# Native fp32 scores, rotary halves swapped by transfers, and a new order in the second attention

## The diff under test

- In the second attention the rotated queries and keys stay fp32, and one native fp32 product makes the scores in place of three passes; the splits of `c_qkT` are gone.
- For heads 1 to 15 two transfers per query or key write the swapped halves of `c_raw` to `c_cross`, and VectorE multiplies all 128 partitions by the signed sine at once. `c_raw` and `c_cross` get two buffers.
- All five engines get a new order of the parts of the second attention.
- In the first attention a column of ones beside the values gives the row sums, in place of ScalarE's accumulation.
- At the start, GpSimd clears the pads ahead of the bias, waits for the rotated queries and keys before it takes on the residual, and makes half of the high parts of the gate and up weights. The high parts of the down weights and of heads 0 to 3 of the second attention are made among the units of the first attention.

The diff, cut to its core:

```diff
-QKV0 = (H0 + 2 * G0) * HD0
+VW0 = HD0 + 1
+QKV0 = QK0 + G0 * VW0
+ZW0 = 2 * (H0 - 1) * VW0
...
-        pool.wait_ge(a_b_loaded, 16)
-        pool.tensor_copy(b16[:], a_b_in[:]).then_inc(b16_ready, 1)
         chain.step(pool.memset(q_pad[:].rearrange("p a b c d -> p (a b c d)"), 0.0))
         chain.step(pool.memset(k_pad[:].rearrange("p a b c -> p (a b c)"), 0.0))
         chain.step(pool.memset(kT[:].rearrange("p a b -> p (a b)"), 0.0))
         chain.done()
         pool.sem_inc(pads_cleared, 1)
+        pool.wait_ge(a_b_loaded, 16)
+        chain.step(pool.tensor_copy(b16[:], a_b_in[:]))
+        chain.done()
+        pool.memset(b16[:, QK0:QKV0].rearrange("p (g d) -> p g d", d=VW0)[:, :, HD0:VW0], 1.0).then_inc(b16_ready, 1)
...
         pool.sem_inc(masks_made, 1)
+        pool.wait_ge(qk_ready, 2 * NT)
...
-        for g in range(N_GROUPS):
-            b_high_down(act, g)
...
-                               a_ps_s(n, k)[:, 0:TRI[2 * u + k]], ACT.Exp, bias=a_nmax[:, n % 2, k:k + 1],
-                               accum_out=a_sums[:, 2 * u + k, h:h + 1]).then_inc(a_probs_ready, 1)
+                               a_ps_s(n, k)[:, 0:TRI[2 * u + k]], ACT.Exp,
+                               bias=a_nmax[:, n % 2, k:k + 1]).then_inc(a_probs_ready, 1)
...
     def a_vector_z(dve, chain, u):
-        dve.wait_ge(a_probs_ready, 2 * H0 * (u + 1))
-        chain.step(dve.reciprocal(a_rsum[:, 2 * u:2 * u + 2, :], a_sums[:, 2 * u:2 * u + 2, :]))
+        dve.wait_ge(a_z_ps, H0 * (u + 1))
+        chain.step(dve.reciprocal(a_rsum[:, :, 0:H0 - 1], a_z_most(u)[:, :, :, HD0]))
+        chain.step(dve.reciprocal(a_rsum[:, :, H0 - 1:H0], a_z_last[:, :, HD0:VW0]))
...
+            if n == H0 + 1:
+                pe.wait_ge(a_z_ready, 4)
...
-                    last = pe.matmul(a_ps_z[u][:, i % 2, h * HD0:(h + 1) * HD0],
+                    last = pe.matmul(a_z_last[:, i % 2, :] if h == H0 - 1 else a_z_most(u)[:, i % 2, h, :],
                                      a_pT[:, n % 2, blocks_of(u).index((j, i)), :],
-                                     qkv[:, j, v0:v0 + HD0], start=(j == 0), stop=(j == i))
+                                     qkv[:, j, v0:v0 + VW0], start=(j == 0), stop=(j == i))
...
-        act.wait_ge(bgu_loaded, 16 * NC)
-        for e in range(E):
+        act.wait_ge(bgu_loaded[0], 16)
+        for e in range(GU_ON_ACT):
...
+            if e == GU_BEFORE_NORM:
+                pool.wait_ge(b_xn_ready, 2)
+            if e == GU_ON_ACT:
+                pool.wait_ge(bgu_loaded[1], 16)
+            if e >= GU_ON_ACT:
+                pool.tensor_copy(wgu_hi[:, :, e, :], wgu_raw[:, :, e, :]).then_inc(bgu_hi_made, 1)
...
-            if t >= 2 and e in (E // 2, E - 1):
-                c_high_head(act, 2 * (t - 2) + e // (E - 1))
...
+            if DOWN_SPLIT_AT <= n < DOWN_SPLIT_AT + N_GROUPS:
+                b_high_down(act, n - DOWN_SPLIT_AT)
+            if n in HEADS_SPLIT_AT:
+                c_high_head(act, HEADS_SPLIT_AT.index(n))
...
+    def swap_head(sp, h, j):
+        if 1 <= h < H1:
+            sp.wait_ge(qk_raw[j], h + 1)
+            for to, frm in ((slice(0, ROT), slice(ROT, P)), (slice(ROT, P), slice(0, ROT))):
+                sp.dma_start(cross[to, h % 2, j, :], raw[frm, h % 2, j, :]).then_inc(qk_swapped[j][h % 2], 16)
...
-                    pool.wait_ge(qk_lo[j], h)
-                pool.tensor_tensor(turn[:, j, cols], raw[:, j, cols], cosT[:, cols],
+                    pool.wait_ge(qk_turned[j], h)
+                pool.tensor_tensor(turn[:, j, cols], raw[:, h % 2, j, cols], cosT[:, cols],
                                    ALU.mult).then_inc((first_cos if first else qk_cos)[j], 1)
...
-        def low_head(h, j, first=False):
-            if c_real(h):
-                cols = columns_of(h, first)
-                pool.wait_ge((first_hi if first else qk_hi)[j], h + 1)
-                pool.tensor_tensor(qkT[1][:, h % 2, j, cols], turn[:, j, cols], qkT[0][:, h % 2, j, cols].bitcast(F32),
-                                   ALU.subtract).then_inc((first_lo if first else qk_lo)[j], 1)
...
+        for s in range(H1 + 3):
+            cos_part(s - 3, 1)
+            prepare_low(s - 1, 0)
+            cos_part(s - 2, 0)
+            prepare_low(s, 1)
+            if RES_AT <= s < RES_AT + NT:
+                pool.wait_ge(c_xn_ready, s - RES_AT + 1)
+                pool.tensor_tensor(xres[:, s - RES_AT, :], xres[:, s - RES_AT, :], c_bo[:], ALU.add).then_inc(c_res_ready, 1)
+            if D_SPLIT_AT < s - 3 < H1:
+                d_low_weights(pool, s - 3 - D_SPLIT_AT - 1)
+        for i in range(H1 - D_SPLIT_AT - 1, len(SPLIT_D)):
+            d_low_weights(pool, i)
...
-                act.activation(raw[:, j, cols], proj_bank(h, j)[:, cols], ACT.Identity, bias=c_bias[:, 1 - j, h:h + 1],
+                if h >= 2:
+                    act.wait_ge(qk_turned[j], h - 1)
+                act.activation(raw[:, h % 2, j, cols], proj_bank(h, j)[:, cols], ACT.Identity, bias=c_bias[:, 1 - j, h:h + 1],
...
-        def high_head(h, j, first=False):
-            if c_real(h):
-                cols = columns_of(h, first)
-                act.wait_ge((first_turned if first else qk_turned)[j], h + 1)
-                if h >= 2:
-                    act.wait_ge(c_scores_ps[NT - 1], h - 1)
-                act.activation(qkT[0][:, h % 2, j, cols], turn[:, j, cols],
-                               ACT.Copy).then_inc((first_hi if first else qk_hi)[j], 1)
...
+        act.activation(c_sums[:, 1, 0:1], ident[:, 0:1], ACT.Exp)
...
+        for s in range(H1 + 6):
+            raw_head(s - 3, 1)
+            exps(s - 4, 0)
+            exps(s - 4, 1)
+            high_pT(s - 5, 0)
+            high_z(s - 6)
+            if s - 3 >= 1:
+                high_v(s - 3)
+            high_pT(s - 5, 1)
+            prepare_high(s)
+            high_pT(s - 5, 2)
+            exps(s - 4, 2)
+            exps(s - 4, 3)
+            raw_head(s - 2, 0)
+            high_pT(s - 5, 3)
+            if D_SPLIT_AT <= s - 3 < D_SPLIT_AT + len(SPLIT_D):
+                d_high_weights(act, s - 3 - D_SPLIT_AT)
...
+        def cross_part(h, j):
+            if h == 0:
+                cross_first(j, False)
+            elif c_real(h):
+                dve.wait_ge(qk_swapped[j][h % 2], 32 * ((h + 1) // 2))
+                crossed[h, j] = chain.step(dve.tensor_tensor(cross[:, h % 2, j, :], cross[:, h % 2, j, :], sinT[:], ALU.mult))
...
-                dve.tensor_tensor(turn[:, j, cols], turn[:, j, cols], cross[:, j, cols],
-                                  ALU.add).then_inc((first_turned if first else qk_turned)[j], 1)
+                if h >= 2:
+                    dve.wait_ge(c_scores_ps[NT - 1], h - 1)
+                dve.tensor_tensor(qkT[:, h % 2, j, cols], turn[:, j, cols], cross[:, h % 2, j, cols],
+                                  ALU.subtract if h == 0 else ALU.add).then_inc((first_turned if first else qk_turned)[j], 1)
...
+        for s in range(H1 + 3):
+            turn_head(s - 1, 0)
+            cross_part(s - 1, 1)
+            invert(s - 2, 2)
+            normalize(s - 2, 0)
+            turn_head(s - 1, 1)
+            normalize(s - 2, 2)
+            invert(s - 2, 3)
+            normalize(s - 2, 1)
+            normalize(s - 2, 3)
+            maxima(s - 1, 0)
+            low_pT(s - 3, 3)
+            maxima(s - 1, 1)
+            cross_part(s, 0)
+            invert(s - 1, 0)
+            invert(s - 1, 1)
+            low_pT(s - 2, 0)
+            low_z(s - 3)
             if s >= 1:
                 low_v(s)
+            low_pT(s - 2, 1)
+            maxima(s - 1, 2)
             maxima(s - 1, 3)
             low_pT(s - 2, 2)
...
-            for k, (a, m) in enumerate(PASSES):
-                pe.matmul(c_ps_s[i % 2][:, 0:TRI[i]], qkT[a][:, h % 2, 1, i * P:(i + 1) * P],
-                          qkT[m][:, h % 2, 0, 0:TRI[i]], start=(k == 0), stop=False)
+            pe.matmul(c_ps_s[i % 2][:, 0:TRI[i]], qkT[:, h % 2, 1, i * P:(i + 1) * P],
+                      qkT[:, h % 2, 0, 0:TRI[i]], start=True, stop=False)
             pe.matmul(c_ps_s[i % 2][:, i * P:TRI[i]], ident_b[:], causal[:], start=False,
                       stop=True).then_inc(c_scores_ps[i], 1)
...
-            if s == -1:
-                c_keep_clock(pe, 14)
...
+        for s in range(H1 + 4):
+            values(s - 3, 0)
+            project(s, 0)
+            transposes(s - 3, 3)
+            values(s - 3, 1)
+            outputs(s - 4)
+            project(s, 1)
+            scores(s - 1, 0)
+            scores(s - 1, 1)
+            values(s - 3, 2)
+            transposes(s - 2, 0)
+            values(s - 3, 3)
+            if s >= 1:
+                c_project_v(pe, s)
+            transposes(s - 2, 1)
+            scores(s - 1, 2)
+            scores(s - 1, 3)
+            transposes(s - 2, 2)
...
+    def c_swaps(sp, heads):
+        for h in heads:
+            swap_head(sp, h, 0)
+            swap_head(sp, h, 1)
...
```

(146 more changed lines are left out.)

2 lines of the change are left out of this document (1 added, 1 removed).

## What the kernel has to compute

```python
x = x + attn0(ln(x))    # 16 heads of 16, 4 key groups, RMS norm and rotary on q and k, causal softmax, fp16 products
x = x + moe0(ln(x))     # a shared SwiGLU expert + the top 2 of 8, hidden width 176, fp32
x = x + attn1(ln(x))    # 16 heads of 128, fp32
x = x + moe1(ln(x))     # GELU experts, the top 2 of 8, hidden width 128, fp32

# attn1, per head
Q, K, V = x @ W_Q + b_Q, x @ W_K + b_K, x @ W_V + b_V
Q, K = rope(Q), rope(K)     # r1 = x1*cos - x2*sin, r2 = x1*sin + x2*cos
scores = where(causal, Q @ K.T / sqrt(128), -inf)
out += softmax(scores) @ V @ W_O
```

## Baseline

| what | value |
|---|---|
| time, median of 3 | 460.98 us |
| profiled execution: span of the slowest core | 454.7 us |
| spans of the 8 cores | 448.0 to 454.7 us |
| PE / PEld busy | 348.6 us (77%) / 291.5 us (64%) |
| DVE / ACT / POOL busy | 377.0 us (83%) / 244.7 us (54%) / 205.4 us (45%) |
| mean granted TensorE clock, by core | 0.929 to 0.966 |
| chain that ended last | DVE 59%, PE 25%, issue 8%, ACT 6%, DMA 2% |
| landing of a 128 KB store of the output, median | 1.8 us |

### Profiler output for the unedited kernel

How to read it: one execution, slowest core, us unless ns; L and a number is a source line. 1 busy time by engine, 2 the same in 40 slices (tenths; PEclk the granted TensorE clock), 3 DMA queues, 4 the chain that set the end, 5 groups by cost and what they waited for, 6 DMA issues and landing times.

```text
span 454.7 us, 7213 instructions; the slowest of 8 cores (448.0 to 454.7 us)
## 1 busy us (share of the span) xinstructions
PE 348.6 (77%) x2388; PEld 291.5 (64%) x2388; DVE 377.0 (83%) x834; ACT 244.7 (54%) x575; POOL 205.4 (45%) x175
## 2 busy tenths in 40 slices
PE   0303776899998896777789777897779888779996
PEld 0102544777788895665668666786667777666686
DVE  2898887675858459799999999999999999986595
ACT  1255998666335233555556556565564555663452
POOL 0599900000004033858657566565665334624164
PEclk9999997899999899989899999999998999999899
DMA  7699000000000009000000050000000000000001
GB/s 121 174 328 359 24 1 1 2 1 0 1 1 2 0 2 355 18 0 0 1 0 2 0 187 0 1 0 2 0 2 0 2 1 1 0 1 1 2 0 48
DMA packets 6148, 18.69 MB, mean 41 GB/s; under 512 B 1368, under 2 KB 2784, under 8 KB 5472
## 3 DMA queue, kind: packets, MB, share of 16 engines
q1 hardware_dynamic: 6112, 18.23, 12.8%
HBM read 17.71 MB, written 0.52 MB: 40 GB/s over the span
## 4 chain that ended last, share of the span: by engine, by line
DVE 59%; PE 25%; issue 8%; ACT 6%; DMA 2%; POOL 0%; DVEq 0%; ACTq 0%; POOLq 0%
DVE c_cross L1390 16%; DVE c_probs L1423 6%; DVE c_nmax L1411 4%; DVE c_pT L1428 4%; DVE c_turn L1398 4%; PE bank L1085 4%; PE bank L1487 3%; DVE a_nmax L664 3%; PE bank L1113 3%; PE bank L1580 2%; PE bank L1905 2%; ACT a_probs L593 2%; DVE c_zT L1434 2%; PE bank L1552 2%; DMA xres<-x 2%
## 5 line engine op out<-in xcount | busy, mean ns | idle before, releaser
L1236 POOL TENSOR_TENSOR c_w_lo<-c_w_raw,c_high 128x512 fp32r<-128x512 f32 x32 | 46.6, 1462 | 97.5 <-ACT c_high L1230 97.5
L1390 DVE TENSOR_TENSOR c_cross<-c_raw,sinT 64x512 f32<-64x512 f32 (+2 forms) x68 | 77.6, 1141 | 2.3 <-ACT c_raw L1310 0.2
L1280 POOL TENSOR_TENSOR c_qkT<-c_turn,c_qkT 128x512 fp32r<-128x512 f32 (+2 forms) x34 | 47.6, 1401 | 44.5 <-ACT c_qkT L1319 44.5
L1273 POOL TENSOR_TENSOR c_turn<-c_raw,cosT 128x512 f32<-128x512 f32 (+2 forms) x34 | 43.3, 1276 | 49.9 <-ACT c_raw L1310 49.9
L1487 PE MATMUL bank<-c_xT,c_high 128*128 128x512 f32 (+2 forms) x144 | 46.2, 407 | 5.6 <-DVE c_v L1405 5.1
L1567 PE MATMUL bank<-ident,c_probs 128*128 128x128 f32 x160 | 25.8, 278 | 31.3 <-DVE c_pT L1428 29.9
L1319 ACT ACTIVATE c_qkT<-c_turn 128x512 fp32r<-128x512 f32 (+2 forms) x34 | 20.6, 605 | 48.8 <-DVE c_turn L1398 48.8
L1423 DVE TENSOR_SCALAR c_probs<-c_probs,c_rsum 128x128 f32<-128x128 f32 (+1 forms) x64 | 42.9, 689 | 0.6
L1567 PEld LDWEIGHTS bank<-ident,c_probs 128*128 128x128 f32 x160 | 18.4, 140 | 38.0 <-issue 36.2
L593 ACT ACTIVATE a_probs<-bank,a_nmax 128x128 f16<-128x128 f32 (+1 forms) x64 | 33.5, 528 | 13.7 <-DVE a_nmax L664 12.8
L1580 PE MATMUL bank<-c_pT,c_v 128*128 128x512 f32 (+2 forms) x192 | 38.5, 338 | 1.4 <-DVE c_pT L1428 1.4
(11 more groups left out here) (241 smaller groups left out, 1015.1 us busy)
## 6 DMA issues: line engine op xcount, KB each, us to landing
c_w_raw<-in_c SPq DMA_DIRECT2D x2, 4096.0 KB, 20.5
b_gu_raw<-in_b SPq DMA_DIRECT2D x2, 1408.0 KB, 15.2
b_dn_raw<-in_b SPq DMA_DIRECT2D x1, 1664.0 KB, 21.4
d_up_raw<-in_d SPq DMA_DIRECT2D x1, 1024.0 KB, 5.1
d_dn_raw<-in_d SPq DMA_DIRECT2D x1, 1024.0 KB, 7.2
xres<-x SPq DMA_DIRECT2D x1, 512.0 KB, 7.0
out<-xres SPq DMA_DIRECT2D x4, 128.0 KB, 1.8
a_w_in<-in_a SPq DMA_DIRECT2D x1, 384.0 KB, 7.3
```

Source lines behind the costliest of these rows:

```text
L1236: pool.tensor_tensor(head_low(h)[:, cols], head_raw(h)[:, cols], head_high(h)[:, cols].bitcast(F32), ALU.subtract).then_inc(w_lo, 1)
L1273: pool.tensor_tensor(turn[:, j, cols], raw[:, j, cols], cosT[:, cols], ALU.mult).then_inc((first_cos if first else qk_cos)[j], 1)
L1280: pool.tensor_tensor(qkT[1][:, h % 2, j, cols], turn[:, j, cols], qkT[0][:, h % 2, j, cols].bitcast(F32), ALU.subtract).then_inc((first_lo ...
L1390: crossed[j] = chain.step(dve.tensor_tensor(cross[to, j, cols], raw[frm, j, cols], sinT[frm, cols], ALU.mult))
```

## Measured

The kernel now needs 12.3% less time.

The change made the kernel faster: 403.54 us as the median of six runs (399.23 to 404.59) beside 460.28 us for the kernel before, a ratio of 0.877 (95% interval 0.8722 to 0.8817). Medians are over all runs, but ratios leave out runs in which the cores of one die show a lower granted clock and a longer time, as one of the kernel before did at 474.72 us.

The account below looks back on a forecast made before the run. The prediction took TensorE to bound the second attention after the change, in place of VectorE. From 461 us it took 30 for the loop, 5 for the start and 1 for row sums: 425 us, range 409 to 442.

Parts of the forecast that it names:

- 30 were forecast: Loop of the second attention: a head takes 12.4 instead of 14.3 us, over 16 heads 30 us less.
- VectorE as the limit before: Second attention, kernel before: VectorE sets the pace, busy 57.86 of 60 us against TensorE's 50.30; a head takes 14.3 us.
- What the swap takes from VectorE per head: Second attention: four half-partition sine products (4.9 us) become two full-width ones (1.5 us); VectorE falls by 3.4 to 10.4 us.
- TensorE then becomes the limit: Second attention after the change: TensorE, at 12.0 us per head before, bounds the head once VectorE needs only 10.4 us.
- The period of 12.4 us: Second attention: time per head after the change, TensorE's 11.8 us plus 0.6 us of waits, instead of 14.3 us.
- a TensorE floor of 11.8: Second attention: TensorE's 12.0 us per head less 0.2 us from native fp32 scores leaves at least 11.8 us.
- the 0.6: Second attention: waits of 0.6 us per head, added to TensorE's 11.8 us.
- The 3.0: Second attention: native fp32 scores cost about 3.0 us per head for 1,280 columns, against 3.2 us in three passes.
- The start, 5 us for GpSimd waiting: Start: a VectorE padding step takes 2.07 us instead of 0.33 beside GpSimd; with GpSimd waiting, 5 us less.
- The strongest way to a slower kernel: Second attention: two swaps land in series ahead of the scores, 1.8 us each; a head 16.0 us; slower by over 0.5%: 0.06.
- 482 us: Whole kernel: about 482 us if both swaps land in series ahead of the scores and a head takes 16.0 us.
- Row sums from the ones column: First attention: row sums from the ones column take work from ScalarE, about a microsecond less in the end.

## Review

### Why the prediction was wrong

The main cause of the result is the loop of the second attention, from its first to its last maximum. It fell from 217.9 to 175.1 us, 42.8 of the 54.8 us that the stages lost between the two profiles, and it fell because the swap by transfers and the new order act together. With native scores in every case, the old order without the swap takes 212.8 us, the swap alone 209.2, the new order alone 223.5, and both 175.1. With both but three-pass scores the loop takes 183.8 us. So native scores are worth about 9 us there, and the pair some 38 us. The new order was tried only as a whole, together with the moved splits of weights and the ones column; which part of it counts is not shown. What it removes is: VectorE's idle time for the swaps, 29.8 us in 100 with the old order, is 0.5 us in 140 with the new one.

By stages, the loop gave 42.8 us where 30 were forecast, the start 10.7 where 5 were, the stretch between the two first maxima 2.7 where 1 was (for the row sums), and the end lost 1.4 us where nothing was forecast.

- VectorE as the limit before, with 14.3 us a head: right. It was busy 96 to 97%, and a head took 14.46 us over the first nine heads and 14.14 over the whole loop. With native scores alone the loop lost only 5.1 us.
- What the swap takes from VectorE per head, 3.4 us out of 13.8, down to 10.4: mis-sized. VectorE still spends 99.16 us of 100, which is 11.2 us of an 11.29 us head. The two full-width products cost 0.97 us each, not 0.77, the four divisions rose from 0.77 to 0.93 us, and the two additions fell from 0.77 to 0.68: 0.8 us more in all, which is the miss. The slow divisions were others than before: 128x128 and 128x512 took 1.25 and 1.09 us in the kernel before, 128x384 and 128x256 take 1.45 and 1.31 us after, so what VectorE loses beside GpSimd moved to other operations.
- "TensorE then becomes the limit": this step failed. TensorE is busy 99.7% after, but with two of three output passes left out it fell to 88.4% and the loop did not get shorter (177.7 us). TensorE, though it leads the chain of waits with 53%, then waits for VectorE's divisions. VectorE holds the period, and TensorE only just fits under it; no run took work from VectorE in the new kernel.
- The period of 12.4 us, a TensorE floor of 11.8 with 0.6 us of waits: this term of the sum was too long. TensorE's busy time came to 11.26 us a head and its waits to 0.03 us; no row stood behind the 0.6. Native scores took 2.7 us instead of 3.0 (23.6 us in 100 us, 8.9 heads). The 3.0 was made of the records' mean duration of 0.592 us, but records overlap: eight of them had kept TensorE busy for 3.6 us, 0.45 each, and the three passes beside it were priced by busy time. The granted clock rose from 0.97 to 1.00 in these stretches. Over the whole loop of core 2 a head lost 2.8 us (14.14 to 11.33) instead of 1.9, which is 42 us in 15 heads; the other 5.0 us of its loop lie between the first and the last maximum of head 15. That the forecast missed by no more is partly luck: VectorE was expected too short and TensorE too long, and the period is set by the one and not by the other.
- The start, 5 us for GpSimd waiting: right in kind, too small. The first maximum came 10.7 us earlier. With GpSimd's old start put back the kernel took 410.08 us, and the first maximum came some 10 us later again. The forecast counted only part of the slow padding (8 us), and not the layer norm at 12.39 us, whose four steps took 5.01 us beside GpSimd's clearing of the pads and 1.38 us after, on core 1. On that core the input also landed 3.2 us earlier than before, but landings differ from core to core in both kernels (the layer norm began at 4.65 to 7.82 us before and at 4.63 to 6.90 after).
- The strongest way to a slower kernel, swaps in series with the rest: it exists, and the new order avoids it. With the old order VectorE idled 29.8 us in 100 for the transfers, yet a head took 13.5 us there and not 16.0, and the kernel 448.62 us: VectorE's busy time had fallen by 27.7 us in 100, about as much as it waited. 482 us was too dark. In the new kernel VectorE waits once for a swap between 200 and 340 us, for 0.5 us. The first swap of all, behind a load of weights, landed only after 5.06 us.
- Row sums from the ones column, about a microsecond: the stage between the two first maxima gave 2.7 us in all. Which part of the change gave them was not tried.

On the waits between VectorE and GpSimd the clearest rows are these, kernel after, core 2: VectorE, then GpSimd (start, us, and in brackets the idle time before and what ended it).

```profile
249.47 1.45 DVE L1444 TENSOR_SCALAR c_probs<-c_probs,c_rsum 128x384 f32<-128x384 f32 x1
```

```profile
249.39 1.31 POOL L1302 TENSOR_TENSOR c_turn<-c_raw,cosT 128x512 f32<-128x512 f32 x1 [4.91 <-ACT c_raw L1331]
```

The division starts 0.08 us behind GpSimd's product and ends 0.22 us after it. All nine 128x384 divisions from 200 to 300 us start 0.07 to 0.08 us behind such a product and take 1.45 us. With native scores and the swap in the old order none of the seven from 200 to 300 us met a GpSimd instruction, and they took 0.41 us on average. The order of the two starts decides in the new kernel too. On core 1 one such division began 0.04 us ahead of the product, and it took 0.41 us:

```profile
274.86 0.41 DVE L1444 TENSOR_SCALAR c_probs<-c_probs,c_rsum 128x384 f32<-128x384 f32 x1
```

```profile
274.90 1.51 POOL L1302 TENSOR_TENSOR c_turn<-c_raw,cosT 128x512 f32<-128x512 f32 x1 [9.61 <-ACT c_raw L1331]
```

The Trainium skill, SBUF — State Buffer, section Who interferes with whom, says that VectorE and GpSimd share one pair of ports as an exclusive lock: whichever issues first has it for its whole instruction, and the other waits. The trace agrees: 1.45 us against 0.41, and the end follows GpSimd's. An order in which these products and the divisions do not meet was not tried; by the two durations, as an estimate, 1.04 us of VectorE's 11.2 us per head are at stake in this division.

### What to carry to other kernels

When an engine's work is moved to transfers, count the landing as well: it helps only if the program has independent work in front of the consumer, so plan the order together with the move, and measure each without the other. VectorE's cost beside a busy GpSimd is not a sum of single durations; what one operation gains, the next may lose. An engine that shows 99% busy is not shown to be the limit until work is taken from it.

### What the runs showed of the hardware

- A VectorE division of 128x384 fp32 took 0.41 us on average where no GpSimd instruction met it and 1.45 us where it started 0.07 to 0.08 us behind a GpSimd product of 1.31 us. At the start, a padding of 128x64 took 0.22 us, or up to 2.14 us beside GpSimd's residual and low parts.
- TensorE lost its clock within one head when VectorE was late: 0.67 on average behind a stretch with 1.33 us busy of 3.40, and 0.89 from 200 to 300 us on core 2 with the swap taken out, against 1.00 with it. The two levels are 1.2 and 2.4 GHz, and a 128x256 matmul went from 0.28 to 0.41 us.
- A swap of 128 KB from one half of the partitions to the other landed 2.3 us after its issue (median of 60), and one issued beside the 4 MB load of weights took 5.06 us. The Trainium skill, SBUF — State Buffer, section The DMA setup-cost knee, gives a fixed cost of about 2 us per transfer whatever its size; the 2.3 us agree.
- Native fp32 scores took 2.7 us a head on TensorE, against 3.2 us in three passes before, at granted clocks of 1.00 and 0.97. In the new kernel, with the clock at 1.00 both times, three passes made the loop 8.7 us longer.
